# Pair sums ahead of the read-out, one sequence of units, and Sobel and two merges on GpSimd in a state-space and diffusion kernel

## The diff under test

In the mixer six of the 32 slots of a chunk (7, 9, 11, 15, 19, 29) are paired with the slot before: GpSimd adds the two `hc` tiles, and TensorE adds the sum alone; the last read-out of each half is issued a slot earlier. In diffusion the units of all four images form one sequence with one preparation at the start. The Sobel differences move from VectorE to GpSimd and are made a unit ahead, in two sets of buffers. In steps 0 and 1 GpSimd adds the `SAME` pair product to the own product, in place of TensorE's identity matmuls.

```diff
+    PAIRED = (7, 9, 11, 15, 19, 29)
...
+        def sum_pair(v):
+
+            wait_unit(pool, hC_done, v)
+            tt(hc[:, v % HC], hc[:, v % HC], hc[:, (v - 1) % HC], ALU.add).then_inc(pair_summed.sem, 1)
...
                 make_hC(v)
+                if s in PAIRED:
+                    sum_pair(v)
...
-            wait_unit(pe, hC_done, v)
+            if i in PAIRED:
+                wait_pair(pe, v)
+            else:
+                wait_unit(pe, hC_done, v)
             for k in range(MH):
                 last = nc.tensor.matmul(y_ps[:, k], ident[:], hc[:, v % HC, k], start=(n == 0), stop=(n == N - 1))
-            last.then_inc(y_acc.sem, 1)
+            last.then_inc(y_acc.sem, 2 if i in PAIRED else 1)
...
-            y = v - 3
-            turn = y >= 0 and y < NG * NU
-            if turn and y % N:
-                add_y(y)
+            ahead = [v - 3, v - 2] if s % N == 1 else [] if s % N == 2 else [v - 3]
+            turns = [y for y in ahead if 0 <= y < NG * NU and not joins_next(y)]
+            for y in turns:
+                if y % N:
+                    add_y(y)
             stage(g, s)
...
+    def units(prep, period, finish):
+
+        prep(0, 0)
+        for u in range(B * NR):
+            period(u, u % 2, finishes=u > 0, prepares=u + 1 < B * NR, ahead=u + 2 < B * NR)
+        finish(B * NR - 1)
...
     @block.gpsimd
...
+        def sobel(u, par):
+
+            cells = "p k r w -> p (k r) w"
+            wait(pool, rows_done, u, 3)
+            tt(dif_two[:, :, :, 0:W + 1].rearrange(cells), row_dif[:, :, :, 0:W + 1].rearrange(cells),
+               row_dif[:, :, :, 1:W + 2].rearrange(cells), ALU.add).then_inc(sobel_done.sem, 1)
+
+        def sobel_ends(u, par):
+
+            cells = "p k r w -> p (k r) w"
+            wait(pool, chan_done, u - 2, 5)
+            wait(pool, side_done, u - 2, 3)
+            wait(pool, coef, u - 2, 6)
+            wait(pool, sobel_done, u, 1)
+            tt(sqy[:, par].rearrange(cells), dif_two[:, :, :, 0:W].rearrange(cells),
+               dif_two[:, :, :, 1:W + 1].rearrange(cells), ALU.add).then_inc(sobel_done.sem, 1)
+            tt(sqx[:, par].rearrange(cells), row_sum[:, :, :, 2:W + 2].rearrange(cells),
+               row_sum[:, :, :, 0:W].rearrange(cells), ALU.subtract).then_inc(sobel_done.sem, 1)
...
+        def merge_same(u, it):
+
+            wait(pool, near_done, u, it + 1)
+            own, same = q_mid[:, OWN], q_mid[:, SAME]
+            tt(own[:, 0], own[:, 0], same[:, 1], ALU.add).then_inc(same_merged.sem, 1)
+            tt(own[:, 1], own[:, 1], same[:, 0], ALU.subtract).then_inc(same_merged.sem, 1)
...
             if finishes:
                 add_residual(u - 1)
+            merge_same(u, 0)
             merge_sides(u, 0)
             if ahead:
                 rows(u + 2, par)
+                sobel(u + 2, par)
+            merge_same(u, 1)
             merge_sides(u, 1)
+            if ahead:
+                sobel_ends(u + 2, par)
             add_source(u, par, 2)
...
     @block.vector
...
+            if it < SAME_STEPS:
+                wait(dve, same_merged, u, 2 * it + 2)
             tt(new, new, flat(q_mid[:, OWN]), ALU.add).then_inc(sums.sem, 1)
...
-        def sobel(u):
-
-            def shifted(t, j):
-                return t[:, :, :, j:j + W].rearrange(cells)
-
-            wait(dve, rows_done, u, 2)
-            wait(dve, chan_done, u - 1, 5)
-            stt(sqy[:].rearrange(cells), shifted(row_dif, 1), 2.0, shifted(row_dif, 0), ALU.mult, ALU.add
-                ).then_inc(sobel_done.sem, 1)
-            wait(dve, rows_done, u, 3)
-            wait(dve, side_done, u - 1, 3)
-            wait(dve, sobel_done, u, 1)
-            tt(sqy[:].rearrange(cells), sqy[:].rearrange(cells), shifted(row_dif, 2), ALU.add).then_inc(sobel_done.sem, 1)
-            tt(sqx[:].rearrange(cells), shifted(row_sum, 2), shifted(row_sum, 0), ALU.subtract
-               ).then_inc(sobel_done.sem, 1)
...
             side_pair(u, par, 0)
             if prepares:
-                sobel(u + 1)
+                denominator(u + 1, 1 - par)
             add_up(u, 0)
-            if prepares:
-                denominator(u + 1)
...
     @block.tensor
...
-            wait(pe, near_done, u, it + 1)
-            nc.tensor.matmul(new[:, 0], ident[:], q_mid[:, SAME, 1], start=False, stop=False, skip_group_check=True)
-            nc.tensor.matmul(new[:, 1], neg_one[:], q_mid[:, SAME, 0], start=False, stop=False, skip_group_check=True)
+            if it >= SAME_STEPS:
+                wait(pe, near_done, u, it + 1)
+                nc.tensor.matmul(new[:, 0], ident[:], q_mid[:, SAME, 1], start=False, stop=False, skip_group_check=True)
+                nc.tensor.matmul(new[:, 1], neg_one[:], q_mid[:, SAME, 0], start=False, stop=False, skip_group_check=True)
```

More of the change, by code:

```diff
@@ L334, in mixer_layer @@
     hC_done = signal("hC_done", NU)
+    pair_summed = signal("pair_summed", len(PAIRED))
     y_acc = signal("y_acc", NU)
@@ L383, in slots, with joins_next, wait_pair @@
                 yield g, s, g * NU + s
+    def joins_next(v):
+        return v % NU + 1 in PAIRED
+    def wait_pair(eng, v):
+        t, s = v // NU, v % NU
+        eng.wait_ge(pair_summed.sem, t * len(PAIRED) + PAIRED.index(s) + 1)
     @block.sync
@@ L516, in make_hC @@
                 pool.wait_ge(c_loaded[v // CG % 2], 16 * (v // CG // 2 + 1))
-            wait_unit(pool, y_acc, v - HC)
+            if v >= HC and joins_next(v - HC):
+                wait_pair(pool, v - HC + 1)
+            else:
+                wait_unit(pool, y_acc, v - HC)
             tt(hc[:, v % HC], hh[:, v % HH],
                c_wide[:, v // CG % 2, v % CG].unsqueeze(1).broadcast_to([P, MH, T]), ALU.mult).then_inc(hC_done.sem, 1)
+        def sum_pair(v):
+            wait_unit(pool, hC_done, v)
+            tt(hc[:, v % HC], hc[:, v % HC], hc[:, (v - 1) % HC], ALU.add).then_inc(pair_summed.sem, 1)
         for g, s, v in slots():
@@ L1012, in _ @@
                 spread_B(v + 2)
-            y = v - 3
-            turn = y >= 0 and y < NG * NU
-            if turn and y % N:
-                add_y(y)
+            ahead = [v - 3, v - 2] if s % N == 1 else [] if s % N == 2 else [v - 3]
[3 more added lines that the diff above has]
+                    add_y(y)
             stage(g, s)
-            if turn and y % N == 0:
-                add_y(y)
+            for y in turns:
+                if y % N == 0:
+                    add_y(y)
 K_STEPS, DT, BN_EPS, GN_EPS1 = 5, 0.2, 1e-3, 1e-5
@@ L1068, in diffusion_layer @@
     root_bias = sb("root_bias", [P, 1])
-    g2_now = sb("g2_now", [P, 2])
     with (
@@ L1146, in diffusion_layer @@
     row_dif = sb("row_dif", [P, KC, ROWS, W + 2])
-    sqy = sb("sqy", [P, KC, ROWS, W])
-    sqx = sb("sqx", [P, KC, ROWS, W])
+    dif_two = sb("dif_two", [P, KC, ROWS, W + 2])
+    sqy = sb("sqy", [P, 2, KC, ROWS, W])
+    sqx = sb("sqx", [P, 2, KC, ROWS, W])
     den = sb("den", [P, KC, ROWS, W])
@@ L1176, in diffusion_layer @@
     LAST = K_STEPS - 1
+    SAME_STEPS = 2
     xh_loaded = signal("xh_loaded", 32)
@@ L1204, in diffusion_layer @@
     seeded = signal("seeded", 2)
+    same_merged = signal("same_merged", 2 * SAME_STEPS)
     acc_mm = signal("acc_mm", K_STEPS)
@@ L1215, in diffusion_layer @@
     out_stored = signal("out_stored", 16)
-    batch_norm = ctx.enter_context(nc.semaphore("batch_norm"))
     sums_open = ctx.enter_context(nc.semaphore("sums_open"))
@@ L1227, in diffusion_layer, with place @@
     block = ctx.enter_context(nc.Block())
[L1229 to L1242, removed]
+    def place(u):
+        return u // NR, u % NR
+    def units(prep, period, finish):
[3 more added lines that the diff above has]
+        finish(B * NR - 1)
     @block.sync
@@ L1247, in _, with load @@
             sp.sem_inc(s.sem, LEAD * s.per)
-        def load(b, r, u, top=False, bottom=False):
+        def load(u):
             wait(sp, hs_done, u - 1, 1)
-            if top:
+            b, r = place(u)
+            if r == 0:
                 sp.dma_start(xh[:, :, 1:], x1_rows[b, :, :, 0:ROWS + 1, :]).then_inc(xh_loaded.sem, 16)
                 sp.dma_start(xh[:, :, 0:1], x1_rows[b, :, :, 1:2, :]).then_inc(xh_loaded.sem, 16)
-            elif bottom:
+            elif r == NR - 1:
                 sp.dma_start(xh[:, :, 0:ROWS + 1], x1_rows[b, :, :, H - ROWS - 1:H, :]).then_inc(xh_loaded.sem, 16)
@@ L1259, in load, with load_residual, store, prep @@
                 for k in range(KC):
-                    sp.dma_start(xh[:, k], x1_rows[b, :, k, bass.ds(r * ROWS - 1, ROWS + 2), :]
+                    sp.dma_start(xh[:, k], x1_rows[b, :, k, r * ROWS - 1:r * ROWS + ROWS + 1, :]
                                  ).then_inc(xh_loaded.sem, 16)
-        def load_residual(b, r, u):
+        def load_residual(u):
             wait(sp, added, u - 1, 1)
[L1265 to L1271, removed]
+            b, r = place(u)
```

(136 more changed lines are left out.)

## The program it belongs to

```python
# layer 0, x: (4, 16384, 256), d_inner 512, 16 states
def step(h, inp):
    u_t, d_t, B_t, C_t = inp
    dA = jnp.exp(d_t[..., None] * A)
    h = dA * h + (d_t * u_t)[..., None] * B_t[:, None, :]
    y = jnp.einsum('bdn,bn->bd', h, C_t)
    return (h, y)
...
x = x + proj(layer_norm(out_proj(y * silu(z)) + skip_scale * x_norm))

# layer 1, h = s0 = group_norm(x)
g = relu(bn(dwconv(h, wg))); g1 = relu(bn(dwconv(h, wg1)))
gy, gx = sobel(h)                       # 3x3, reflected edges
Dx = 1.0 / (gy * gy / 4 + 1.0)
Dy = 1.0 / (gx * gx / 4 + 1.0)
ux = 0.5 * (roll(g, 1, axis=2) - roll(g, -1, axis=2))
vy = 0.5 * (roll(g1, 1, axis=3) - roll(g1, -1, axis=3))
Ax, Ay, Bx, By, E = g * DT, g1 * DT, Dx * DT, Dy * DT, (ux + vy) * DT
D = 1.0 / (1.0 + 2.0 * Bx + 2.0 * By)
...
for _ in range(5):
    prev = h
    h = D * (c0 * h0 - 2.0 * E * h + cm_x * roll(h, 1, axis=2) + cp_x * roll(h, -1, axis=2)
             + cm_y * roll(h, 1, axis=3) + cp_y * roll(h, -1, axis=3))
    h = h + D * (2.0 * DT) * s0
    h0 = prev
x = x + relu(bn(h))
```

## Where the time went without the edit

| what | measured |
|---|---|
| time, median of 3 runs | 25278.42 us (25273.01 to 25282.01) |
| profiled execution | 25273.13 us, its span 25271.3 us |
| granted TensorE clock | 0.974 of full speed |
| busy over the span | DVE 90%, PE 89%, POOL 72%, ACT 54% |
| mixer, 8000 to 16000 us | PE 7365, DVE 7219, POOL 5998, ACT 5134 us busy |
| diffusion, 18500 to 25000 us | DVE 5913, PE 5677, POOL 4477, ACT 2481 us busy |
| Sobel on DVE (L1622, L1627, L1628), 18000 to 24000 us | 120.2 + 278.0 + 109.0 = 507.2 us busy in 90 units |

### Its profile

The page is one execution under the profiler, slowest core; times in us unless marked ns, Lnnn a source line. Parts: engine busy times, 40 slices in busy tenths (PEclk is TensorE's granted clock), DMA queues, the critical chain, the costliest instruction groups (busy, mean ns, idle before and its releaser), DMA issues. The chain is left out here.

```text
span 25271.3 us, 205982 instructions
## 1 busy us (share of the span) xinstructions
PE 22504.0 (89%) x59676; PEld 10406.6 (41%) x59676; DVE 22725.8 (90%) x19425; ACT 13720.7 (54%) x26650; POOL 18127.8 (72%) x9859
## 2 busy tenths in 40 slices
PE   4999999999999999999999999989889888988898
PEld 1444444444444444444444444433333333333333
DVE  7999999999899999998999999979989998998999
ACT  3666666666666666666666666643333333333433
POOL 3777777777777777777777777767767776776776
PEclk9999999999999999999999999999999999999999
DMA  4222222222222222222222222210000000000000
GB/s 145 80 78 80 80 78 80 80 80 79 79 80 80 79 79 80 80 79 78 80 80 78 78 80 80 78 45 27 29 27 29 27 28 28 27 30 27 29 27 27
DMA packets 474988, 1597.46 MB, mean 63 GB/s; under 512 B 37905, under 2 KB 237969, under 8 KB 338689
## 3 DMA queue, kind: packets, MB, share of 16 engines
q1 hardware_dynamic: 473856, 1584.29, 17.8%
HBM read 1445.74 MB, written 138.41 MB: 63 GB/s over the span
## 5 line engine op out<-in xcount | busy, mean ns | idle before, releaser
L518 POOL TENSOR_TENSOR hc<-hh,c_wide 128x1024 f32<-128x1024 f32 x4096 | 9647.4, 2359 | 3952.0 <-DVE hh L768 3950.5
L768 DVE TENSOR_TENSOR_SCAN hh<-dA_ps,hh 128x1024 f32<-128x1024 f32 x4096 | 9347.2, 2282 | 275.5 <-ACT dA_ps L563 275.5
L853 PE MATMUL y_ps<-hc,ident 128*128 128x512 f32 x16384 | 7885.5, 604 | 0.0
L563 ACT ACTIVATE dA_ps<-delta,decay 128x511 f32<-128x511 f32 x8192 | 5316.3, 681 | 1801.1 <-DVE hh L768 1796.3
L759 DVE TENSOR_TENSOR hh<-du,B_ps 128x1022 f32<-128x1022 f32 x4096 | 4925.9, 1203 | 737.0 <-PE B_ps L843 637.3
L853 PEld LDWEIGHTS y_ps<-hc,ident 128*128 128x128 f32 x16384 | 3166.3, 194 | 2994.4 <-issue 2690.1
L843 PE MATMUL B_ps<-bc,select 96*128 96x512 bf16 x4096 | 1593.9, 389 | 562.9 <-DVE hh L759 550.2
L1730 PE MATMUL work_b<-sn,taps 128*128 128x508 f32 (+2 forms) x4608 | 2003.4, 588 | 31.8 <-issue 31.8
L1730 PE MATMUL work_a<-sn,taps 128*128 128x508 f32 (+2 forms) x4608 | 2009.0, 589 | 15.1
L886 PE MATMUL G<-xi,conv_of 128*128 128x512 f32 x4096 | 1925.2, 592 | 3.0 <-ACT xs L607 2.3
L1501 POOL TENSOR_TENSOR q_mid<-q_mid,src 128x1024 f32<-128x1024 f32 x384 | 908.0, 2365 | 1395.0 <-DVE q_mid L1569 1395.0
(11 more groups left out here) (201 smaller groups left out, 34457.5 us busy)
## 6 DMA issues: line engine op xcount, KB each, us to landing
c_wide<-c_dram SPq DMA_DIRECT2D x1024, 1024.0 KB, 4.6
xh<-x_dram SPq DMA_DIRECT2D x240, 384.0 KB, 4.8
stat_x<-in_x SPq DMA_DIRECT2D x32, 2048.0 KB, 7.8
xt<-in_x SPq DMA_DIRECT2D x128, 512.0 KB, 5.8
xr<-in_x SPq DMA_DIRECT2D x128, 512.0 KB, 5.7
x_dram<-x SPq DMA_DIRECT2D x128, 512.0 KB, 6.7
xres<-x_dram SPq DMA_DIRECT2D x128, 512.0 KB, 5.4
out<-ot SPq DMA_DIRECT2D x128, 512.0 KB, 3.3
```

Of the source, the lines that this page charges most:

```text
L518: tt(hc[:, v % HC], hh[:, v % HH], c_wide[:, v // CG % 2, v % CG].unsqueeze(1).broadcast_to([P, MH, T]), ALU.mult).then_inc(hC_done.sem, 1)
L563: last = nc.scalar.activation(dA_ps[:, v % 2, k, 1:T], delta[:, t % 2, m, 1:T], ACT.Exp, scale=decay[:, m, n:n + 1])
L768: nc.vector.tensor_tensor_scan(states, dA_ps[:, v % 2].rearrange("p k t -> p (k t)"), states, 0.0, ALU.mult, ALU.add).then_inc(scan_done.s ...
L853: last = nc.tensor.matmul(y_ps[:, k], ident[:], hc[:, v % HC, k], start=(n == 0), stop=(n == N - 1))
```

## Measured

New time over old: 0.9735, so faster.

The changed kernel takes 24,605.66 us (24,602.84 to 24,618.45), 0.9735 of the time before, 95% interval 0.9718 to 0.9752: 672 us less than the 25,277.82 us before (medians of four runs each). The span of its profiled execution is 24,603.3 us at a granted TensorE clock of 0.952.

A forecast was written before the change was run, and what follows sets the result against it. VectorE and TensorE were taken to share the mixer's limit. From 25278 us, 770 less in the mixer and 40 less in diffusion (units 140 more, joints 180 less) gave 24,470 us, range 23,950 to 24,950 us.

The forecast's parts named there:

- mixer gain: Mixer: pair sums and earlier last read-out save 6 of 9.8 us VectorE waits a chunk, 128 x 6 = 770 us less.
- units of diffusion: Diffusion: a unit goes from about 64.9 to 66 us, 128 x 1.1 = 140 us more.
- three joints between images: Between images: VectorE takes 74 us from last sum to next first product, 13 us own work; three joints save some 180 us.
- the split of those 9.8 us: Mixer: VectorE's waits for TensorE at L759 and L794; the earlier last read-out takes most of the wait at L794.
- the way to slower: GpSimd, 14 us more a chunk, cancels the mixer gain; turns lengthen units by 5 us: 25,740 us; chance of slower 0.06.
- turns with GpSimd: Diffusion step 1: VectorE operations with both inputs in SBUF alternate with GpSimd's, giving back most of the Sobel's 5.6 us, perhaps more.

## Afterwards

### Why the prediction was right, and where a size was off

The forecast was 24,470 us, between 23,950 and 24,950; 24,606 us were measured, so the time lies 136 us above the point and inside the range. It was made of a mixer gain of 770 us, units of diffusion that grow from 64.9 to 66 us (140 us more) and three joints between images, stretches in which VectorE mostly waits, that go away (180 us less). The mixer and what else stands ahead of diffusion gave 607 us, the units took 134 us more, the three joints gave 205, and the first unit took 10 us more.

**The main cause is the six pair sums in the mixer.** The kernel without them, all else changed, took 25,110 us, 505 us more, or 3.9 us in each of 128 chunks. VectorE scans and waits for TensorE's `B_ps`, which stands in TensorE's queue behind the read-out matmuls. The timeline of TensorE in the changed kernel shows a slot whose read-out went into the next one's pair, and then one with read-out and convolution:

```profile
8016.10 0.39 PE L864 MATMUL B_ps<-bc,select 96*128 96x512 bf16 x1 [0.17 <-DVE hh L780]
...
8016.71 1.99 PE L910 MATMUL G<-xi,conv_of 128*128 128x512 f32 x4 [0.22 <-ACT xs L628]
...
8019.42 0.39 PE L864 MATMUL B_ps<-bc,select 96*128 96x512 bf16 x1 [0.72 <-DVE hh L780]
...
8023.08 0.38 PE L864 MATMUL B_ps<-bc,select 96*128 96x512 bf16 x1
...
8023.30 1.88 PE L877 MATMUL y_ps<-hc,ident 128*128 128x512 f32 x4
...
8025.02 1.88 PE L910 MATMUL G<-xi,conv_of 128*128 128x512 f32 x4
...
8026.73 0.38 PE L864 MATMUL B_ps<-bc,select 96*128 96x512 bf16 x1
```

From one `B_ps` to the next the full slot takes 3.65 us (8,023.08 to 8,026.73), more than the 3.31 us that VectorE needs where it waits for nothing (scans at 15,962.14 and 15,965.45 us). The relieved slot is through 2.60 us after its `B_ps` began (8,019.42 - 0.72 - 8,016.10) and then waits 0.72 us for VectorE. A pair takes 1.72 us out of the queue (8,023.30 to 8,025.02), six of them 10.3 us a chunk; 3.9 us reach the time. As these slots show, TensorE's queue sets the pace in some slots, and in others it waits for VectorE.

**The mixer gain was sized too high: 6 us a chunk were expected of the 9.8 us in which VectorE waited for TensorE, and 4.7 came (606.6 us / 128, over all that stands ahead of diffusion; 4.9 from 4000 to 12000 us).** The step that failed is the split of those 9.8 us. The prediction let the earlier last read-out take most of the 4.8 us at `y_ps`, and the pairs some of the 5.0 us at `B_ps`. With the earlier read-out alone the wait for `y_ps` did vanish, but the wait for `B_ps` rose from 5.0 to 7.9 us a chunk, and the chunk was 0.9 us shorter. With the pairs alone it was 4.2 us shorter. Both waits are the same lateness of TensorE's queue: reordering mostly moves it, fewer passes reduce it. With both, 4.7 us a chunk at `B_ps` stay. Some of them stand behind the output projection, where 12 passes of L961 and L964 are in the queue of one slot:

```profile
8008.10 1.46 PE L961 MATMUL G<-out_w,xs 128*128 128x256 f32 x6
8009.40 0.38 PE L864 MATMUL B_ps<-bc,select 96*128 96x512 bf16 x1
...
8009.81 1.22 DVE L780 TENSOR_TENSOR hh<-du,B_ps 128x1022 f32<-128x1022 f32 x1 [0.49 <-PE B_ps L864]
```

**GpSimd did not hold up the mixer**, which was the way to slower. It still waits 11.7 us a chunk for the scan after the change, and from 4000 to 12000 us VectorE never waits for it.

**The unit of diffusion was right: 66 us forecast, 65.9 measured.** The reason held too: taking the Sobel off VectorE saved 5.6 us, and turns with GpSimd took most of it back. VectorE's five diffusivities, the operations that make the coefficients from the gradients, take 11.9 us instead of 7.1 and its denominator 1.62 instead of 1.39, together 5.0 us. With GpSimd's SAME merges and last two Sobel operations of step 1 narrowed to 2 of 128 columns, the rest of their results left out, the five took 8.4 us, the unit 62.5 us and the kernel 24,190 us. That the unit came out longer than before, and not only as long, the prediction put down to the turns, and there the close hit is in part luck. VectorE also waits 1.39 us a unit for the side products that GpSimd merges instead of 0.39 (126.9 / 91 and 35.4 / 90), and 3.22 instead of 2.77 us for TensorE's sums; the prediction had neither wait in its sum. That is -5.6 + 5.0 + 1.0 + 0.45 = 0.85 us, of the 1.1 us by which the unit grew. The granted TensorE clock in diffusion was 0.91 instead of 0.96; how much of the 0.45 us comes from it no run separates. The Trainium skill, page "SBUF — State Buffer", section "Who interferes with whom", says that a VectorE instruction with two inputs in SBUF contends with a GpSimd instruction that reads SBUF, that the port pair they share is an exclusive lock, and that the order of issue decides which of the two blocks. The trace agrees: 1.23 us alone, up to 3.36 us beside GpSimd, and the products that read `state_ps` or `B_ps` in PSUM keep their 1.20 to 1.23 us.

**The GpSimd merges of the SAME product cost time by themselves.** With them back on TensorE, and the Sobel still on GpSimd, the kernel took 24,466 us, 140 us less, and a unit took 64.8 us, as before the change. So the Sobel's move gained nothing in the unit, and the 1.1 us by which the unit grew come from the merges. The prediction had not judged them apart.

**The joints gave about 205 us, 180 were forecast.** The two units on either side of a joint took 198.7 us with it before and take 130.2 us after. Diffusion from its first product on took 8,449.7 us instead of 8,511.2, as the longer units took most of the gain. This is read from the two traces; the sequence of units was not run by itself.

### What to carry to other kernels

When an engine with one queue is late, the waits for several of its results are one lateness: count how many passes leave the queue in the slots that are over the pace, and don't add up the waits. Before moving work from VectorE to GpSimd, list the VectorE operations with both inputs in SBUF that will meet it; the moved operation and those take turns, and a saving of 5.6 us came to nothing here. Try each part of such a move by itself: without the merges of the SAME product the same change was 140 us faster. Idle time of GpSimd beside VectorE work that reads one input from PSUM was free to use here: the pair sums in the mixer took 14.1 us a chunk (924.4 / 65.4), and VectorE's product and scan kept their 1.20 and 2.28 us.

### What the runs showed of the hardware that was not expected

In the timeline the turns go one for one where both engines have work queued: the five diffusivities of VectorE had GpSimd's operations between them, and without the two short merges the next, longer ones took their turns (11.9 us became only 11.6).

In the changed kernel TensorE stands idle in step 1 and comes back at the lower clock level. A window of the changed kernel (length, then busy us of PE, PEld, DVE, ACT and POOL, granted clock, DMA share, GB/s), then in the timeline its restart and the same two passes 13 us later:

```profile
20423.40:20425.20 1.80, 1.80 (x2) 0.81 (x3) 1.80 (x2) 0.21 (x1) 1.80 (x1) 0.50 0.01 5
```

```profile
20423.40 2.04 PE L1747 MATMUL state_ps<-q_mid,ident 128*128 128x512 f32 x2 [9.82 <-DVE q_mid L1627]
...
20436.16 1.02 PE L1747 MATMUL state_ps<-q_mid,ident 128*128 128x512 f32 x2
```

After 9.82 us without a matmul the granted clock was 0.50, the 1.2 GHz level, and two passes took 2.04 us; later, at a granted clock of 1.00 (20,428.5 to 20,436 us), they took 1.02. From 18000 to 23000 us the clock is 0.91 after against 0.96 before, and 0.95 with the SAME products back on TensorE.

GpSimd's time did not go by elements: a sum of 128x1040 with both inputs in the one tile `row_two` took 2.03 us and one of 128x1024 from two tiles 2.36 us. No run here tells why.
